# Sixteen products without use on TensorE, and a fourth stream of the mixing moved to it

**Trace summary.** One profiled execution on the slowest core, in us unless ns is written; L12 is line 12 of the kernel. 1 busy time (PEld: TensorE's weight loads), 2 busy tenths in 40 slices (PEclk: granted clock), 3 DMA queues, 4 the chain that ended last, 5 costly groups with the idle time before them and its releaser, 6 DMA issues. The chain is left out here.

```text
span 628.0 us, 6466 instructions; the slowest of 8 cores (622.3 to 628.0 us)
## 1 busy us (share of the span) xinstructions
PE 465.1 (74%) x1866; PEld 291.4 (46%) x1866; DVE 515.1 (82%) x1145; ACT 335.7 (53%) x546; POOL 407.2 (65%) x179
## 2 busy tenths in 40 slices
PE   2499799999899797996789987773777879350005
PEld 0376477775656454554465533333433435350003
DVE  4696754423899698999799999999999988499997
ACT  2322322225789899889789798875444421330002
POOL 0645533301999787897699997996999990097000
PEclk9999799998899798999799997995699999575557
DMA  7997613201532232236167367683243220000001
GB/s 213 323 325 212 200 46 97 68 1 52 184 85 84 84 80 71 79 118 191 21 230 241 95 203 238 203 250 117 73 148 112 97 68 0 1 1 1 1 1 67
DMA packets 25382, 73.47 MB, mean 117 GB/s; under 512 B 4019, under 2 KB 4659, under 8 KB 24260
## 3 DMA queue, kind: packets, MB, share of 16 engines
q1 hardware_dynamic: 25348, 73.07, 37.4%
HBM read 71.98 MB, written 1.08 MB: 116 GB/s over the span
## 5 line engine op out<-in xcount | busy, mean ns | idle before, releaser
L932 POOL TENSOR_TENSOR vy<-u_sb,bbc 128x1024 f32<-128x1024 f32 x128 | 302.1, 2397 | 69.6 <-DVE u_sb L1058 37.9
L1068 DVE TENSOR_TENSOR_SCAN hring<-bank_pair,vy 128x512 f32<-128x512 f32 x256 | 293.2, 1202 | 21.1 <-ACT bank_pair L774 9.6
L774 ACT ACTIVATE bank_pair<-dt_sb,alog 128x512 f32<-128x512 f32 x256 | 176.8, 691 | 67.4 <-DVE hring L1068 65.6
L497 PE MATMUL bank<-idn,hring 128*128 128x128 f32 x512 | 75.7, 295 | 55.6 <-DVE hring L1068 55.3
L497 PEld LDWEIGHTS bank<-idn,hring 128*128 128x128 f32 x512 | 61.5, 150 | 93.0 <-DVE hring L1068 87.0
L402 PE MATMUL bank<-hT_part,w_parts 128*128 128x512 f32 x384 | 98.7, 412 | 4.7 <-POOL hT_part L891 3.6
L511 PE MATMUL bank<-tmp,idn 128*128 128x512 f32 x192 | 95.4, 622 | 2.2 <-DVE zth L1087 2.2
L402 PEld LDWEIGHTS bank<-hT_part,w_parts 128*128 128x128 f32 x384 | 72.9, 192 | 27.8 <-issue 6.1
L884 POOL TENSOR_TENSOR w_parts<-wring,w_parts 128x1024 fp32r<-128x1024 f32 x16 | 38.5, 2415 | 55.3 <-DVE w_parts L1003 35.8
L750 ACT ACTIVATE tmp<-bank,ccm 128x512 f32<-128x512 f32 x96 | 65.0, 677 | 6.7 <-PE bank L497 6.7
L578 PE MATMUL bank<-wring,z_sb 128*128 128x512 f32 x128 | 58.9, 608 | 0.5 <-DVE z_sb L1107 0.5
(11 more groups left out here) (154 smaller groups left out, 542.0 us busy)
## 6 DMA issues: line engine op xcount, KB each, us to landing
wring<-in_w_in SPq DMA_DIRECT2D x32, 512.0 KB, 4.8
wring<-in_w_mod SPq DMA_DIRECT2D x32, 512.0 KB, 6.9
bbc<-b_rows SPq DMA_DIRECT2D x63, 256.0 KB, 4.2
dt_sb<-in_w_mod_cols SPq DMA_DIRECT2D x8, 1024.0 KB, 13.9
wring<-in_w_out SPq DMA_DIRECT2D x16, 512.0 KB, 3.5
vy<-in_x SPq DMA_DIRECT2D x4, 512.0 KB, 8.6
u_sb<-in_x SPq DMA_DIRECT2D x1, 1024.0 KB, 11.4
z_sb<-in_x_proj SPq DMA_DIRECT2D x1, 768.0 KB
```

What stands on the lines that cost most here:

```text
L497: mm = pe.transpose(ps[4 + tt][:, j * P:(j + 1) * P], hring[:, (GK * step + j) % HR, M0 + tt * P:M0 + (tt + 1) * P], idn[:])
L774: act.activation(ps[6 + i % 2][:], dt_sb[:, kt, :], ACT.Exp, scale=alog[:, kt, n:n + 1]).then_inc(s["da_ready"], 1)
L932: pool.tensor_tensor(vy[:, i % VR:i % VR + 2], u_sb[:, kt % UR:kt % UR + 2], b, ALU.mult).then_inc(s["v_ready"], 1)
L1068: dve.tensor_tensor_scan(hring[:, i % HR], ps[6 + i % 2][:], vslot(i), 0.0, ALU.mult, ALU.add).then_inc(s["scan_done"], 1)
```

**Timings so far.**

| | before |
|---|---|
| time, median of 3 runs | 630.33 us (628.35 to 632.29) |
| profiled execution, its own time | 629.96 us |
| its span (slowest of 8 cores) | 628.0 us (622.3 to 628.0) |
| mean granted TensorE clock, slowest core | 0.883 |
| busy: PE, DVE, ACT, POOL | 465.1, 515.1, 335.7, 407.2 us |

**Computes.**

```python
h = layernorm(x) * (1 + cb) + sb
x_norm = h * rsqrt(mean(h * h) + RMS_EPS)
H_res  = sinkhorn_log((x_norm @ W_res.T).reshape(B, T, 4, 4) + H_res_base)     # 50 iterations
H_pre  = softmax(x_norm @ W_pre.T + H_pre_base)
H_post = softmax(x_norm @ W_post.T + H_post_base)
H_res  = (1 - g) * I + g * H_res
streams = h.reshape(B, T, 4, 256)
y     = einsum('btnc,btn->btc', streams, H_pre) @ W_branch
mixed = einsum('btij,btjc->btic', H_res, streams)
x = x + gb * (mixed + einsum('btc,btn->btnc', y, H_post)).reshape(B, T, 1024)
```

**Change tried.** Ahead of the logits of tile 1, TensorE issues four products of 128x128 by 128x256 whose result nobody reads, into bank 0. Ahead of the mixing it issues twelve such products into bank 5, after a signal that VectorE gives before the fifth round from the end of the balancing. The mixing of tile 1 goes to TensorE in all four streams.

```diff
-ON_PE = 3
+ON_PE = 4
+WARM = (4, 12)
...
+            def keep_warm(bank, count):
+                for _ in range(count):
+                    pe.matmul(ps[bank][:, 0:C], corner[:], mod_parts[:, 0, 0:C], start=True, stop=True)
             pe.wait_ge(s["ffn_in"], 16 * 3)
             for tt in range(MT):
+                if tt:
+                    keep_warm(0, WARM[0])
                 pe.wait_ge(s["h2_done"], tt + 1)
...
             pe.wait_ge(s["x1_done"], MT)
+            pe.wait_ge(s["near_end"], 1)
+            keep_warm(5, WARM[1])
             for i in range(ON_PE):
...
                 for turn in range(turns):
+                    if r == 2 and turn == turns - 5:
+                        dve.memset(rs0, 0.0).then_inc(s["near_end"], 1)
                     balance(ask if turn == turns - 1 else None)
```

More of the change, by code:

```diff
@@ L202, in build @@
             pre_diag pre_turned pre_ev branch_mm y_scaled x1_done mix_diag mix_mm out_ready out_st ccb_done
-            act_own pool_own dve_own corner_done dt_read parts_ready sum_mm hc_ready acc_done y_copied w_high w_split hT_high hT_split""".split()
+            act_own pool_own dve_own corner_done dt_read parts_ready near_end sum_mm hc_ready acc_done y_copied w_high w_split hT_high hT_split""".split()
         s = {n: ctx.enter_context(nc.semaphore(n)) for n in names}
```

**Estimate beforehand.** The end of the program was taken as serial, with VectorE, ScalarE and TensorE handing on small results and TensorE idle, then slow. 630.3 less 2.1 (logits) and 1.0 (mixing with stores) gave 627.2 us, range 625.0 to 629.8 us.

**Effect.** The edit hardly moved the run time (-0.46%).

The changed kernel took 626.82 us (median of 9 runs, 625.24 to 630.53) where the kernel before took 630.33 us (628.35 to 632.29, also 9 runs). The ratio is 0.9954, with a 95% interval of 0.9932 to 0.9975: about 2.9 us faster. In the profiled execution the span of the slowest core went from 628.0 to 625.0 us. Two of 25 further executions of the kernel before, made beside the experiments, took 646 and 663 us with several cores at a lower granted clock, and its median there leaves them out.

A forecast was written before the change was run, and what follows sets the result against it.

The forecast's parts named there:

- The step on the logits: Logits of tile 1: four products in the idle gap keep the clock at its upper level; 2.1 us leave the path.
- 0.5 us for quicker transposes: Transposes ahead of the first copy at the logits: estimated to give back 0.5 us, beside 1.64 us on the products.
- The step on the mixing: End of the program: twelve products raise the clock before the mixing, TensorE takes sixteen products; 1.0 us with earlier stores.
- priced at 0.46 us: Mixing on TensorE: each product takes 0.46 us after the clock rises, 0.92 us before; sixteen end near 623.1 us.
- VectorE's 0.4 us a product: Mixing on VectorE: about 0.4 us a product, so it is free 1.6 us earlier, near 621.5 us.
- The term that was too small: Stores at the end: starting earlier, counted together with the mixing in one gain of 1.0 us.
- The case that the prediction feared: Mixing: clock doesn't rise on the twelve products, sixteen more end near 633 us, kernel about 637 us; slower by over 1% 0.03.

**Why the prediction was right.**

The kernel went from 630.33 to 626.82 us, ratio 0.9954 (0.9932 to 0.9975); 627.2 us was predicted, by 2.1 us at the logits and 1.0 us at the mixing with its stores. The main cause is TensorE's granted clock in two short stages on the path: it stays at 1.00 through the logits, and has risen to 1.00 before the mixing begins, so that TensorE can take the fourth stream. The profile shows 3.1 us on the slowest cores: 1.8 us at the logits, 0.9 us at the mixing and 0.5 us at the stores.

The step on the logits, that products without use between the two tiles keep the clock up, held in its mechanism. Before, the clock fell from 1.00 to 0.50 at the tile change in all eight cores, and the eight products of tile 1 took 3.61 us; with four products in the gap it stayed at 1.00 on six of eight cores, and they took 1.97 us. With the four products alone taken out the stage, from the first transpose of tile 1 to the copy of its logits, went back from 3.67 to 5.45 us. One term was too large: the prediction added 0.5 us for quicker transposes. They did become quicker, 1.09 us instead of 1.97, but their results are copied by ScalarE, which is busy with the sum of squares of the tile until about 537.2 us in either kernel; the time from the first transpose to the first product of the logits went only from 1.81 to 1.66 us. This reason is read from the timelines; no kernel tests it. The stage gave 1.8 us and not 2.1. Nor did the prediction see that four products don't hold the clock on every core: on two cores of eight the gain was 0.8 to 0.9 us.

The step on the mixing, that twelve products without use raise the clock ahead of it, held too: the clock was expected to rise about 5 us after the first of them, and rose 4.0 us after it on the slowest core; they were expected to end as the mixing begins, and ended 0.94 us before it. Other kernels with these products show a rise after 2.8 to 6.1 us, and at 6.0 us the twelve ended only as the mixing began, so that the lead of five rounds has little to spare. A product was priced at 0.46 us and took 0.45 (7.17 us for sixteen). That price rests on a row read wrongly: the prediction has TensorE 4.86 us at the lower clock in the mixing of before, but a mean of 0.57 over the slice from 620 to 621 us puts the rise at 620.86 us, 5.15 us after the start, and the same sum then gives 0.45 us. VectorE's 0.4 us a product is not in the row named for it, but held: sixteen took 6.42 us. The mixing, from VectorE's first product to the end of its last sum, fell by 0.91 us, from 9.00 to 8.09; the prediction had counted 0.76. The term that was too small is the stores. From the last sum to the end of the span it took 3.8 us before and 3.3 us after: the first store goes out 1.33 us ahead of the last, where it was 0.87 us, and the DMAs move 157 GB/s in that time, where it was 24, so less is left when the last one starts. The prediction spoke of earlier stores but counted only some 0.2 us for them. The two wrong sizes cancelled, which is luck: 2.1 and 1.0 were predicted, 1.8 and 1.4 measured.

The prediction did not say that neither half of the change at the mixing is of use alone. With the twelve products but three streams the mixing took 9.00 us, as before, although TensorE was done 2.0 us ahead of the sums; with four streams but no twelve products it took 10.3 to 11.0 us (13.4 to 13.5 us to the end of the span, against 12.8 to 13.2 before), for TensorE began at 0.50 and took up to 10.01 us. Only both together give 8.09 us. With the twelve products 8.8 us earlier the clock rose and fell again before the mixing, which took 10.2 to 11.1 us: it is not enough that TensorE has run before.

The case that the prediction feared, a kernel of about 637 us because the clock doesn't rise on the twelve products, came in no core. The Trainium skill, in "TensorE: Matmul & The Clock Gate", Part 1, says that the moment of the rise differs from run to run of one kernel. The traces agree, from core to core of one execution: the twelve took 6.98 to 7.48 us over the eight cores of the changed kernel, and the sixteen of the mixing without them 9.34 to 10.01 us over four cores.

What the whole times can't show: the kernels with one part undone lie at 629.7 to 630.4 us beside 631.38 us of before, with intervals of some 0.5%, and the changed kernel was not run beside them. That their parts are worth 1.5 to 2.1 us each rests on the stages of the traces, which agree to some tenths of a microsecond over cores, not on those times. The moment at which a core reaches these stages differs by up to 6 us between the cores of one execution, before as after, which is more than the change gives.

**What to carry to other kernels.**

Where TensorE waits for other engines in a serial stretch, look at the granted clock in that stretch beside its durations: work without use in the gap pays if the products behind it are on the path, and pays nothing where another engine ends later. Work can move to an engine that has just been brought to its higher clock; moved alone, the same work made the stage longer. Place such products so that they end just ahead of the real ones: ended 8.7 us or more ahead, they gave nothing.

**What the runs showed that was not expected.**

The fall of the clock does not follow the length of TensorE's rest. Before the change all eight cores had the same 2.73 us of rest between the tiles, after the same products. In core 1 the clock fell some 0.2 us after the last product (which ended at 529.31 us), in core 4 some 3.1 us after it, when the transposes of tile 1 had begun. Core 1, then core 4 (stretch, length, busy time of PE, PEld, DVE, ACT and POOL, granted clock, DMA share, GB/s):

```profile
529.02:530.02 1.00, 0.28 (x3) 0.18 (x2) 1.00 (x2) 0.25 (x2) 0.00 (x0) 0.73 0.00 0
530.02:531.02 1.00, 0.00 (x0) 0.00 (x0) 0.86 (x5) 0.00 (x0) 0.00 (x0) 0.50 0.00 0
```

```profile
532.03:533.03 1.00, 0.00 (x0) 0.00 (x0) 1.00 (x2) 0.00 (x1) 0.00 (x0) 1.00 0.00 0
533.03:534.03 1.00, 0.98 (x6) 0.98 (x7) 0.06 (x1) 1.00 (x2) 0.00 (x0) 0.72 0.00 0
```

With the twelve products moved 8.8 us earlier, one core's clock was still at 1.00 more than 3.7 us after the last of them (it ended at 604.24 us, and the stretch from 606 to 608 us shows 1.00). So one trace of one core doesn't tell how long a rest a kernel may take.
